# A selective-scan kernel whose VectorE side work moves to other engines, with B and C loaded four states at a time

## The diff under test

- B and C are loaded in groups of four states in place of two, still into rings of eight: half as many DMAs, each of 1 MB.
- The sum of the second net's output and the skip path (`mix_in`, VectorE) becomes two more matmuls by the identity in `fc2`, into the same PSUM bank, and a ScalarE copy (`mix_out`) to SBUF.
- The first norm's scale (`norm_scale`) goes to GpSimd as a plain product; the gain moves into the scale operands of ScalarE's `norm_out` and `skip_path`.
- The second norm's product (`y_norm`) goes to GpSimd, which reads the reciprocal deviation from a new SBUF tile `yrs` instead of PSUM.
- The residual is added by one DMA of GpSimd's queue that accumulates `x1_scratch` into `fin`; the load into `xres` and two GpSimd additions per unit go.
- VectorE's loop over the units is opened with a given slot for its head.
- Several steps get other slot numbers.

```diff
--- before.py
+++ after.py
@@ -28,19 +28,19 @@
 EXP_LN = "natural_log_exp_and_others"
 
-RING, RGRP = 8, 2
+RING, RGRP = 8, 4
 NGRP = RING // RGRP
 DEEP = 8
...
 DBANKS, DU_BANK, Y_BANK, W_BANK, V_BANK = 3, 3, 4, 5, 7
 
-F_Z, F_ZC, F_CONV, F_SILU, F_BC, F_BCC, F_DT, F_ABS, F_E, F_LN = 0, 1, 2, 7, 8, 9, 10, 11, 12, 13
-F_X1, F_X2, F_DTS = 12, 15, 18
-B_YZ, B_OUTP, B_YMC, B_YVAR, B_YRSTD, B_YN = LAG + 1, 9, 10, 11, 13, 19
-B_FC1, B_GELU, B_FC1L, B_FC2, B_XI, B_XK = 20, 22, 23, 26, 28, 29
-U_HAT, U_MEAN, U_CEN, U_SQ, U_VAR, U_RSTD, U_XG, U_XN = 3, 4, 5, 6, 7, 8, 12, 14
-U_XG1, U_WOUT, U_FIN, U_RES = 30, 29, 31, 1
-S_LOADX, S_STORE, S_SHIFT = 0, 22, (28, 40)
+F_Z, F_ZC, F_CONV, F_SILU, F_BC, F_BCC, F_DT, F_ABS, F_E, F_LN = 0, 1, 2, 7, 8, 9, 10, 11, 12, 14
+F_X1, F_X2, F_DTS = 13, 17, 19
+B_YZ, B_OUTP, B_YMC, B_YVAR, B_YRSTD, B_YN = LAG + 1, 9, 10, 11, 13, 15
+B_FC1, B_GELU, B_FC1L, B_FC2, B_XI, B_XK = 18, 20, 21, 24, 26, 29
+U_HAT, U_MEAN, U_CEN, U_SQ, U_VAR, U_RSTD, U_XG, U_XN, U_XN1 = 3, 4, 5, 6, 7, 8, (11, 30), 13, 31
+U_WOUT, U_FIN, U_RES = 29, 31, 3
+S_LOADX, S_STORE, S_SHIFT = 0, 20, (28, 40)
 
 
@@ -86,7 +86,7 @@
         bcd = nc.dram_tensor("bc_scratch", (2, 2, 2, NS, T), F32, kind="Internal").ap()
 
-        AW = (2 * RING + 3 * DEEP + 6) * T
+        AW = (2 * RING + 3 * DEEP + 4) * T
         XR0, XR1 = 18 * WW, 18 * 130
         arena = sb("arena", [P, AW])
@@ -102,9 +102,8 @@
                             for k in range(3)]
         o += 3 * DEEP * T
-        xres = arena[:, o:o + 2 * T]
-        gel = [arena[:, o + 2 * T:o + 4 * T], arena[:, o + 4 * T:o + 6 * T]]
-        assert o + 6 * T <= AW
+        gel = [arena[:, o:o + 2 * T], arena[:, o + 2 * T:o + 4 * T]]
+        assert o + 4 * T <= AW
 
 
@@ -163,6 +162,8 @@
         xn = sb("xn", [P, NJ, 2, 3 + T])
         c_kb = sb("c_kb", [P, NJ])
+        c_kg = sb("c_kg", [P, NJ])
+        yrs = sb("yrs", [P, T])
         xk = sb("xk", [P, NJ, T])
         xi = sb("xi", [P, NJ, T])
@@ -217,7 +218,7 @@
         u_sq, u_var, u_ln, u_rstd, u_xg, u_xn = [sem(f"u_{n}") for n in ("sq", "var", "lnvar", "rstd", "xg", "xn")]
         u_hist, u_shift = sem("u_hist"), [sem(f"u_shifted{j}") for j in range(NJ)]
-        u_wout, u_fin, u_res, u_xr, u_out = [sem(f"u_{n}") for n in ("wout", "fin", "res", "xres_loaded", "stored")]
+        u_wout, u_fin, u_res, u_out = [sem(f"u_{n}") for n in ("wout", "fin", "residual_added", "stored")]
 
         p_z, p_zc, p_conv, p_silu, p_dt = [sem(f"p_{n}") for n in ("z", "z_copied", "conv", "silu", "dt")]
@@ -298,13 +299,8 @@
                                      [P, RGRP * T])).then_inc(loaded[r], 16)
 
-            def load_res(u):
-                sp.wait_ge(u_res, u + 1)
-                sp.dma_start(xres.rearrange("p (a j t) -> p a j t", a=1, j=NJ),
-                             x1s[bass.ds(u, 1)].rearrange("u p j t -> p u j t")).then_inc(u_xr, 16)
-
             def store_out(b, t, u):
-                sp.wait_ge(u_res, u + 2)
+                sp.wait_ge(u_res, u * 16 + 16)
                 sp.dma_start(outv[bass.ds(b, 1), :, :, bass.ds(t * T, T)].rearrange("b p j t -> p b j t"),
                              fin[:, :, :].rearrange("p (a j) t -> p a j t", a=1)).then_inc(u_out, 16)
@@ -345,7 +341,6 @@
 
             def turn(b, t, v):
-                load_res(v)
                 for g in range(whole):
                     load_bc(v + 1, g)
@@ -365,7 +360,6 @@
                 turn(NB - 1, t, sp.snap(t + (NB - 1) * UPB))
             turn(NB - 1, UPB - 2, NU - 2)
-            load_res(NU - 1)
             store_out(NB - 1, UPB - 1, NU - 1)
             sp.wait_ge(u_out, 16 * (NU + 1))
@@ -399,7 +393,6 @@
             pool.wait_ge(s_coef, 1)
             pool.sem_inc(s_c, 1)
-            pool.sem_inc(u_res, 1)
             pool.sem_inc(u_out, 16)
 
@@ -444,16 +437,24 @@
             def result(u):
                 pool.wait_ge(u_fin, u + 1)
-                pool.wait_ge(u_xr, (u + 1) * 16)
-                for j in range(NJ):
-                    ins = pool.tensor_tensor(fin[:, j, :], xres[:, j * T:(j + 1) * T], fin[:, j, :], ALU.add)
-                ins.then_inc(u_res, 1)
+                pool.dma_start(fin[:, :, :].rearrange("p (a j) t -> p a j t", a=1),
+                               x1s[bass.ds(u, 1)].rearrange("u p j t -> p u j t"), accum_op=ALU.add).then_inc(u_res, 16)
+
+            def y_norm(u, j):
+                pool.wait_ge(p_yrs, 2 * u + j + 1)
+                pool.tensor_tensor(yn[:, :], yn[:, :], yrs[:, :], ALU.mult).then_inc(p_yn, 1)
+
+            def norm_scale(u, j):
+                pool.wait_ge(u_rstd, u + 1)
+                wait(pool, p_xk, 2 * (u - 1) + j + 1)
+                pool.tensor_tensor(xhat[:, j, :], xl[:, j * T:(j + 1) * T], rstd[:, :], ALU.mult).then_inc(u_xg, 1)
 
             def emit(u):
...
                 for j in range(2):
                     fu, fj = next_of(u, j)
+                    bu, bj = last_of(u, j)
                     for s in range(NQ):
                         if exists(u):
@@ -464,6 +465,11 @@
                             if s == F_DTS + c and exists(fu):
                                 dt_sum(fu, fj, c)
+                        if exists(bu) and s == B_YN:
+                            y_norm(bu, bj)
+                        for i in range(NJ):
+                            if j == 0 and s == U_XG[i] and exists(u + 1):
+                                norm_scale(u + 1, i)
                         if j == 1 and s == U_RES and exists(u - 1):
                             result(u - 1)
@@ -544,7 +550,8 @@
                 for c in range(2):
                     rows = slice(c * DM, (c + 1) * DM)
-                    ins = act.activation(xn[rows, j, c, 3:], xhat[rows, j, :], ACT.Identity, bias=c_bn[rows, j:j + 1])
+                    ins = act.activation(xn[rows, j, c, 3:], xhat[rows, j, :], ACT.Identity, bias=c_bn[rows, j:j + 1],
+                                         scale=c_gn[rows, j:j + 1])
                 ins.then_inc(u_xn, 1)
 
@@ -602,7 +609,7 @@
                 act.activation(ysq[:, :], PS[:, V_BANK, :], ACT.Ln, bias=c_eps).then_inc(p_yln, 1)
                 act.wait_ge(p_yln, s + 1)
-                act.activation(PS[:, V_BANK, :], ysq[:, :], ACT.Exp, scale=-0.5).then_inc(p_yrs, 1)
+                act.activation(yrs[:, :], ysq[:, :], ACT.Exp, scale=-0.5).then_inc(p_yrs, 1)
 
             def gelus(u, j):
@@ -614,12 +621,16 @@
                 act.preload_act_table_set(EXP_LN)
 
+            def mix_out(u, j):
+                act.wait_ge(p_f2, 2 * u + j + 1)
+                act.activation(xi[:, j, :], PS[:, V_BANK, :], ACT.Copy).then_inc(p_xi, 1)
+
             def skip_path(u, j):
                 s = 2 * u + j
...
                 wait(act, p_xi, s - 1)
                 act.activation(xk[:, j, :], xhat[:, j, :], ACT.Identity, bias=c_kb[:, j:j + 1],
-                               scale=c_skip).then_inc(p_xk, 1)
+                               scale=c_kg[:, j:j + 1]).then_inc(p_xk, 1)
 
             def final(u):
@@ -654,7 +665,7 @@
                                     step(fu, fj)
                         if exists(bu):
-                            for step, at in ((y_copy, B_YMC), (y_rstd, B_YRSTD), (gelus, B_GELU)):
+                            for step, at in ((y_copy, B_YMC), (y_rstd, B_YRSTD), (gelus, B_GELU), (mix_out, B_XI)):
                                 if s == at:
                                     step(bu, bj)
@@ -668,9 +679,9 @@
                             skip_path(fu, fj)
                         if j == 0:
-                            if s == U_XG1 and exists(u + 1):
+                            if s == U_XN1 - 1 and exists(u + 1):
                                 history(u + 1, 1)
-                            if s == U_XG1 + 1 and exists(u + 1):
+                            if s == U_XN1 and exists(u + 1):
                                 norm_out(u + 1, 1)
                             if s == U_FIN and exists(u - 1):
@@ -822,11 +833,15 @@
 
             def fc2(u, j):
+                pe.wait_ge(p_xk, 2 * u + j + 1)
                 pe.wait_ge(p_gel, 2 * u + j + 1)
                 for h in range(2):
                     for c in range(2):
-                        ins = pe.matmul(PS[c * DM:(c + 1) * DM, V_BANK, :], wfc2[:, h, :], gel[h][:, c * T:(c + 1) * T],
-                                        start=(h == 0), stop=(h == 1))
+                        pe.matmul(PS[c * DM:(c + 1) * DM, V_BANK, :], wfc2[:, h, :], gel[h][:, c * T:(c + 1) * T],
+                                  start=(h == 0), stop=False)
+                for c in range(2):
+                    rows = slice(c * DM, (c + 1) * DM)
+                    ins = pe.matmul(PS[rows, V_BANK, :], ident[rows, rows], xk[rows, j, :], start=False, stop=True)
                 ins.then_inc(p_f2, 1)
 
@@ -980,6 +995,7 @@
                 link(dve.scalar_tensor_tensor(out=c_kb[:, j:j + 1], in0=c_bn[:, j:j + 1], scalar=c_skip, in1=c_b2,
```

(35 more changed lines are left out.)

## The computation

```python
x = x + _L0_conv_ref(_gn(x), ...)          # 3x3 patches, weighted per image by a pooled, normed projection
x = x + _L1_conv_ref(_gn(x), ...)

# _L1_conv_ref
x_norm = layernorm(x_flat, g_norm, b_norm)                      # over the 256 channels of a token
xs = transpose(x_norm.reshape(B, L, 4, DM), (2, 0, 1, 3)).reshape(4 * B, L, DM)
ym = mamba(xs, ...)
yn = layernorm(ym, g_norm1, b_norm1)
yn = gelu(yn @ W_fc1.T + b_fc1, approximate=False) @ W_fc2.T + b_fc2
ym = yn + skip_scale * xs
y = einsum('bchw,oc->bohw', xi, W_out)                          # xi: the four chunks of ym side by side
return silu(y * scale + (bn_b - bn_mean * scale))

# mamba
xc = silu(conv1d(xz[..., :DI]) + b_conv);  x_dbl = xc @ W_xproj.T
dt = softplus(x_dbl[..., :RK] @ W_dt.T + b_dt);  Bm, Cm = x_dbl[..., RK:RK + NS], x_dbl[..., RK + NS:]
h = exp(dt * A) * h + dt * Bm * xc         # one token after the other, 128 channels x 16 states
y = sum over n of h * Cm;  y = (y + xc * D_par) * silu(z);  return y @ W_outp.T
```

## The kernel as it stood

| what | value |
|---|---|
| time, median of 3 | 17902.42 us (17888.45 to 17912.59) |
| the profiled execution | 17908.17 us, span 17906.5 us |
| busy over the span | VectorE 97%, TensorE 82%, GpSimd 74%, ScalarE 68% |
| 6000 to 17000 us, busy in 11000 us | VectorE 10839.15, TensorE 9331.48, GpSimd 9024.20, ScalarE 8108.60 |
| DMA in that stretch | share 0.83, 284 GB/s; granted TensorE clock 0.92 |
| VectorE's idle time in front of instructions, whole span | 105.4 us behind its own dt·x product (L1079), 63.8 us for the B load (55 times), 56.8 us for the second fc matmul in front of the mixing sum L1089 (71 times) |
| SyncE queue, 9000 to 9520 us | L297 waited 379.9 us for GpSimd's product (L423), 133 times |

### Profiler output for the unedited kernel

How to read it: one execution, slowest core, us unless ns; L and a number is a source line. 1 busy time by engine, 2 the same in 40 slices (tenths; PEclk the granted TensorE clock), 3 DMA queues, 4 the chain that set the end, 5 groups by cost and what they waited for, 6 DMA issues and landing times.

```text
span 17906.5 us, 195737 instructions
## 1 busy us (share of the span) xinstructions
PE 14739.6 (82%) x32306; PEld 5493.1 (31%) x32306; DVE 17362.2 (97%) x19618; ACT 12098.0 (68%) x16084; POOL 13332.3 (74%) x14289
## 2 busy tenths in 40 slices
PE   1777888888888888888888888888888888888888
PEld 0332333333333333333333333333333333333332
DVE  8888999999999999999999999999999999999999
ACT  0112777777777777777777777777777777777776
POOL 0002888888888888888888888888888888888887
PEclk9898999999999999999999999999999999999998
DMA  4234888888888888888888888888888888888887
GB/s 172 111 112 147 285 284 285 283 285 288 282 286 283 283 283 282 285 283 287 283 286 282 289 282 286 282 281 283 283 283 283 284 281 287 284 287 279 287 280 264
DMA packets 1353746, 4807.93 MB, mean 269 GB/s; under 512 B 157016, under 2 KB 157536, under 8 KB 1337312
## 3 DMA queue, kind: packets, MB, share of 16 engines
q1 hardware_dynamic: 1336288, 4740.33, 77.5%
q0 software_dynamic: 17408, 67.11, 1.0%
HBM read 4571.69 MB, written 167.77 MB: 265 GB/s over the span
## 4 chain that ended last, share of the span: by engine, by line
DVE 32%; issue 29%; POOL 15%; ACT 10%; PE 9%; DMA 2%; DVEq 2%; SPq 0%; POOLq 0%; ACTq 0%
DVE arena L1112 17%; POOL arena L423 11%; PE PS L848 5%; DVE arena L1041 4%; DVE PS L1103 4%; ACT arena L640 3%; POOL rlu L429 2%; DMA arena<-bc_scratch 2%; PE PS L845 2%; DVE PS L1079 1%; ACT wlog L587 1%; POOL init L417 1%; ACT vab L585 1%; DVE xl L1065 1%; DVE bnst L915 1%
## 5 line engine op out<-in xcount | busy, mean ns | idle before, releaser
L423 POOL TENSOR_TENSOR arena<-arena 128x512 f32<-128x512 f32 x8192 | 10537.7, 1294 | 1028.1 <-DVE arena L1112 899.0
L1112 DVE TENSOR_TENSOR_SCAN arena<-arena,init,PS 128x512 f32<-128x512 f32 x8192 | 10423.3, 1272 | 2.9 <-ACT arena L640 0.5
L848 PE MATMUL PS<-arena,ident 128*128 128x512 f32 x16384 | 8431.8, 646 | 564.9 <-POOL arena L423 564.7
L640 ACT ACTIVATE arena<-dt,aneg 128x512 f32<-128x512 f32 x8192 | 5468.8, 712 | 1212.9 <-DVE arena L1112 1185.4
L1103 DVE TENSOR_TENSOR PS<-arena,PS 128x512 f32<-128x512 f32 x8192 | 5559.2, 679 | 178.5 <-DVE PS L1079 105.4
L848 PEld LDWEIGHTS PS<-arena,ident 128*128 128x128 f32 x16384 | 3203.9, 205 | 5659.9 <-issue 3590.6
L417 POOL TENSOR_TENSOR init<-arena,keepc 128x2 f32<-128x2 f32 x4096 | 844.6, 206 | 1255.4 <-DVE arena L1112 1253.4
L845 PE MATMUL PS<-xc,dgd 128*128 128x512 f32 x1024 | 849.4, 924 | 901.9 <-DVE yz L1120 901.9
L815 PE MATMUL PS<-yn,wfc 64*128 64x512 f32 x1536 | 806.7, 927 | 611.1 <-DVE yn L1083 611.1
L396 POOL DMA_DIRECT2D x_scratch<-arena x64 | 48.4, 756 | 1578.0 <-DVEq L1045 1543.8
L613 ACT ACTIVATE arena<-PS,cols 128x512 f32<-128x512 f32 x512 | 323.7, 683 | 1311.0 <-PE PS L822 1311.0
(11 more groups left out here) (154 smaller groups left out, 13552.9 us busy)
## 6 DMA issues: line engine op xcount, KB each, us to landing
arena<-bc_scratch SPq DMA_DIRECT2D x8192, 512.0 KB, 4.9
xn<-xn SPq DMA_DIRECT2D x512, 128.5 KB, 4.3
arena<-in_x SPq DMA_DIRECT2D x64, 1024.0 KB, 4.5
x_scratch<-arena POOLq DMA_DIRECT2D x64, 1024.0 KB, 4.6
xl<-x_scratch SPq DMA_DIRECT2D x128, 512.0 KB, 7.8
arena<-x_scratch SPq DMA_DIRECT2D x128, 512.0 KB, 5.5
out_y<-fin SPq DMA_DIRECT2D x128, 512.0 KB, 5.9
arena<-in_x SPq DMA_DIRECT2D x48, 1152.0 KB, 4.9
```

Of the source, the lines that this page charges most:

```text
L423: pool.tensor_tensor(prod[:, r, :], hst[:, r, :], crep[:, q % RING, :], ALU.mult).then_inc(q_prod, 1)
L640: act.activation(decay[:, q % DEEP, :], dt[:, j, c * T:(c + 1) * T], ACT.Exp, scale=aneg[:, n:n + 1]).then_inc(q_exp, 1)
L848: pe.matmul(PS[:, Y_BANK, :], ident[:, :], prod[:, q % DEEP, :], start=False, stop=(n == NS - 1), skip_group_check=True).then_inc(q_sum, 1)
L1112: dve.tensor_tensor_scan(hst[:, q % DEEP, :], decay[:, q % DEEP, :], PS[:, drive_bank(q), :], init[:, q:q + 1], ALU.mult, ALU.add).then_in ...
```

## On the chip

Faster: a run takes 1.2% less time than it did.

The changed kernel took 17694.24 us (median of 4, 17686.6 to 17699.28) beside 17905.42 us for the kernel before in the same comparison: a ratio of 0.9883, with a 95% interval of 0.9866 to 0.990. It is 211 us faster, just under half of the 425 us that were forecast.

What follows compares the result with a forecast made beforehand. VectorE, busy 98.5% of the scan stage, was taken as the bound: 466 us of instructions and 57 us of waits removed gave 17380 us; 100 us of B stalls made it 17480 us, within 17330 to 17800 us.

Steps and rivals of the forecast that it cites:

- The saving on VectorE: Scan stage: six instructions leave VectorE in each of 128 units, 3.64 us a unit, 466 us in all.
- The late B loads: SyncE's loads of B, now 1 MB behind another 1 MB: short stalls, 0.8 us a unit, 100 us in all.
- the step that failed: TensorE's additional matmuls and ScalarE's two copies: claimed to fit in idle time, with no cost added.
- the way to the other side: B 2.5 us late, or y_norm on GpSimd holding fc1 and the gate's sums: 18650 us; slower had chance 0.13.
- The loop head: Head of VectorE's loop over units: priced at next to nothing, since the timeline shows no gap there.

## Looking back

### Why the prediction was wrong

**The main cause of the measured 211 us.** A unit of 512 tokens has 64 slots, each with one scan on VectorE. The kernel took 17694 us in place of 17905 us, 211 us less, where 425 us less were forecast. Six VectorE instructions a unit left the engine that bounds the scan stage, and its busy time fell by 412 us, from 17362.2 to 16950.6 us. Its idle time rose by 201 us, from 544 to 746 us. The rise is made of 108 us more waiting for B (63.8 to 171.7 us) and 152 us more in front of the gate (2.8 to 154.8 us), less 57 us for the mixing sum that no longer waits there. The gate is VectorE's product of the summed states with silu(z), which needs TensorE's sum. The gain is 214 us short of the forecast: 152 us at the gate, 54 us of busy time that was not saved, and 8 us at the B loads.

**The saving on VectorE: right to within 54 us.** The prediction added 0.58, 0.65 and 0.59 us, twice each in 128 units, to 466 us; measured were 412 us. The difference is the dt·x product, which wasn't touched but grew from 942 to 1045 ns in the mean, 53 us for 512 of them. A pair from the changed kernel's timeline shows both engines slow:

```profile
8984.40 2.94 POOL L416 TENSOR_TENSOR arena<-arena 128x512 f32<-128x512 f32 x2
8984.48 1.75 DVE L1089 TENSOR_TENSOR PS<-dt,xc 128x512 f32<-128x512 f32 x1
```

The product takes 0.68 us undisturbed and 1.75 us here, beside two GpSimd products of 2.94 us together that take 2.5 us elsewhere. The drive and the gate, which have one operand in PSUM, keep their 0.68 us beside GpSimd; dt·x has both in SBUF. The Trainium skill, "SBUF — State Buffer", section "SBUF: two separate sides", says that a VectorE operation with two SBUF inputs and a GpSimd one that reads SBUF lock each other out of a shared port pair, and these rows agree. The one that begins second is lengthened: the 114 dt·x products of units 10 to 119 that began while GpSimd stood idle took 0.67 us, and the GpSimd operation that began within them took 1.64 us in place of 1.27 us. So the length hangs on where the two fall, not on how busy GpSimd is. A unit has four dt·x products, ahead of slots 0, 16, 32 and 48; the rise is all in the last of them, from 0.98 to 1.67 us in the mean, while the third fell from 1.39 to 1.16 us. It stayed at 1.60 and 1.68 us in the last with the first norm's scale or the second norm's product taken off GpSimd again, so these are not what lengthens it. The new slot numbers of GpSimd's other steps are left as the likely reason; no run changed them alone. With the first norm's scale back on VectorE, that scale, which also reads two SBUF operands, took 923 ns where the kernel before has 727 ns.

**The late B loads: the size came out, in part by luck.** SyncE issues the loads of the scan's B and C in one order, C of a group of slots ahead of B of the next group. The prediction gave 100 us for B loads that land late; measured were 108 us more. It argued that B keeps its notice of some 6 us while 1 MB takes longer to land. Both figures are near what the traces show (means over units 10 to 119). In the kernel before, the load that VectorE stood for, of slots 30 and 31, was issued 6.1 us before VectorE was ready for it and landed after 6.1 us; in the changed kernel it is the load of slots 32 to 35, issued 6.5 us before and landing after 7.7 us. But the larger transfers are not the cause of the new wait, since the regrouping gives notice as well as taking time. With groups of two put back into the changed kernel the notice was only 4.5 us for a landing of 6.2 us, VectorE waited even longer for B, 217 us, and the kernel took 17725 us; with groups of four in the kernel before it waited only 69 us. B is late because SyncE issues it behind a C load that waits for GpSimd's products, and GpSimd has two more instructions ahead of those products: with groups of two in both, the product that this C load waits for ended 7.2 us after the start of its scan in the kernel before and 8.5 us in the changed one. With the second norm's product taken off GpSimd B was issued 1.5 us earlier against the scans and the wait fell from 172 to 32 us. With the first norm's scale taken off it fell to 89 us, there in part because VectorE itself came later to the load.

**The gate: the step that failed.** The prediction held that what went to TensorE and ScalarE fits in their idle time, and its sum had no term for the gate; 152 us came. As the way to the other side it named the second norm's product on a lagging GpSimd, which holds the first fc matmul and so the sums behind it in TensorE's order. That chain is there, but it is the small part: 37 us, in front of the gate of slot 21, in 34 of the 128 units.

```profile
3102.43 3.68 PE L826 MATMUL PS<-yn,wfc 64*128 64x512 f32 x6 [2.52 <-POOL yn L445]
3106.04 2.08 PE L863 MATMUL PS<-arena,ident 128*128 128x512 f32 x2
...
3108.15 0.69 DVE L1120 TENSOR_TENSOR yz<-PS,sz 128x512 f32<-128x512 f32 x1 [1.31 <-PE PS L863]
```

The large part, 115 us in front of the gate of slot 37, came by a chain that it did not name. The second half of the first norm's scale, in slot 30, must follow the product of that slot on GpSimd, which itself follows the scan, and it takes 1.27 us instead of 0.73 us. It ended 3.2 us later against the scans than on VectorE; ScalarE stood in norm_out (the step that writes the normed input) for it, the final SiLU, the next projection, the convolution and the last sum came 3 us later, and the slack ahead of the gate was less. With the scale alone back on VectorE the gate's wait fell to 5 us; without TensorE's two additional matmuls a half unit nothing changed (17697 us, the gate 165 us); with the second norm's product back on VectorE the part at slot 37 stayed, 126 us, and the part at slot 21 was gone. Busy shares of 68 and 82% for ScalarE and TensorE said nothing of this: the chain crosses four engines, and the first three have idle time to spare.

**The loop head: priced at next to nothing, and worth 631 us.** The change opens VectorE's loop with a given slot for its head. The prediction gave that no price, as the timeline of the kernel before shows no gap there, which was true of that kernel only. With a plain loop head the changed kernel took 18325 us and would have been slower than the kernel before; VectorE stood 598 us behind nothing but the issue of instructions, and 664 packets of instructions were fetched in place of 40. Groups of four alone, in the kernel before, cost 874 us in the same way. That the sum isn't off by this too is luck: it missed both a cost of the loop as changed and the gain that cancels it. The Trainium skill, "Runtime: NRT & Kernel Launch", section "Instruction fetch mechanics", says that instructions stream in blocks of 16 KiB into a small memory and that a taken branch to a block that isn't there has to wait for a fetch; the stalls at the head and the 624 additional packets, some five in each of 126 turns, agree.

**What each move was worth.** The second norm's product on GpSimd took 128 us off VectorE's busy time and brought at least as much waiting, 140 us for B and 26 us at the gate: without this move the kernel took 17673 us, 22 us less. The 95% intervals of the two ratios overlap, so that it costs time is not shown, only that it gains none. The first norm's scale is worth 100 us there in spite of the gate's wait (17794 us without the move). Groups of four took 31 us less than groups of two, with the loop head as it is; there the intervals overlap as well. How much the residual's accumulating transfer and the mixing sum by themselves are worth was not tried.

### What to carry to other kernels

Before an instruction is moved off the bounding engine, follow who waits for its result, across all in-order engines, and count when the new engine can start it behind its own work: an idle share of a quarter is no evidence that a result comes in time. When an edit adds or drops instructions in a long loop, waits included, look at the loop head for idle time behind nothing but "issue", and at the count of instruction packets, and give the head's place in the same edit. A transfer that stands in a queue behind one that waits for a lagging engine is late with that engine; smaller transfers did not help here.

### What the runs showed that I had not expected

- Two programs whose VectorE work is the same, instruction by instruction, differ by 631 us (17694 and 18325 us) by the loop head alone; 624 more packets of 8 KB were fetched, some five a turn, at 3.6 us in front of the first drive and 1.6 us in front of a scan soon behind it.
- A VectorE product of 0.68 us with both operands in SBUF took up to 1.75 us when it began beside a GpSimd product already running, and 0.67 us when it began first, with GpSimd's operation the longer one (1.64 in place of 1.27 us); operations with one operand in PSUM stayed at 0.66 to 0.70 us.
- 1 MB of B or C in one transfer landed in 5.8 us (median), 512 KB in 4.9 us, and the DMA share fell from 0.83 to 0.80 at 284 and 288 GB/s.
